# Reordering VectorE's work in a window-attention loop, taking GpSimd's inverse roots before its subtractions, and moving three normalizations to GpSimd

## The chip, the cores and the metric

The kernel runs on one core of a Trainium2 chip. The metric is the device time of one execution in microseconds (us); the median of three runs of the kernel before is 186.34 us. Five engines run their own instruction streams in order and meet only at semaphores: TensorE (matrix products; PE in the profile, PEld its weight loads), VectorE (DVE), ScalarE (ACT), GpSimd (POOL) and SyncE (SP), which here only issues transfers. An instruction that waits for a semaphore holds everything behind it on its own engine.

## The reference, cut to what matters

The input `x` has four images of 64 x 64 positions and 64 channels, all float32. Two blocks follow each other, each with a group normalization in front and a residual sum behind:

```python
def _gn(v, G=32, eps=1e-05):                  # groups of 2 channels, over all rows and columns
    g = v.reshape(B_, H_, W_, G, C_ // G)
    m = jnp.mean(g, axis=(1, 2, 4), keepdims=True)
    s = jnp.var(g, axis=(1, 2, 4), keepdims=True)
    return ((g - m) / jnp.sqrt(s + eps)).reshape(v.shape)
...
x = x + _L0_conv_ref(_gn(x), ...)   # shifted 8x8 windows, 2 heads of 32:
                                    # softmax(q k' * scale + rel_pos, masked) v, then W_out, b_out
x = x + _L1_conv_ref(_gn(x), ...)   # in each image row: f, g (8 wide), h (64 wide) from x;
                                    # sigmoid(f g') h
```

The second group normalization needs mean and variance of a whole image of the first block's output `x1`, so no row of an image can enter the second block before all of that image's rows have left the first.

## The kernel before, in words

**Layout.** Two images share the 128 partitions (64 channels each), so there are two pairs of images. A pair is cut into 8 chunks of 8 image rows (512 columns), so there are 16 chunks. All of `x` lies in one tile `image`, which the first block overwrites with `x1`.

**First block, one turn per chunk.** The loops over `i` on the four engines are software-pipelined. In turn `i` TensorE makes queries and keys of chunk i+2 (`queries_keys`, L463), transposes the scores of chunk i (`transpose_scores`, L512, one call for each half), makes the scores of chunk i+1 (`scores`, L484), transposes the outputs of chunk i-1 (`transpose_o`, L541), weighs the values of chunk i (`weigh_values`, L530, two halves), makes the values of chunk i+2 (`values`, L501) and projects the outputs of chunk i-1 (`project`, L551). In turns 1 to 3 it also transposes a late chunk of the input (`transpose_x`, L426), in the bank where the first half of the weighed values had been.

VectorE adds the position bias to the scores (`add_bias`, L894, two halves), finds the row maxima (`find_max`, L899), adds the projected outputs into `image` (`add_residual`, L918, three pieces), divides the weighed values by their sums (`normalize_o`, L905 and L907, a reciprocal and a product for each half), and collects statistics with `bn_stats`: of the last eight chunks of `x` in the first turns (`x_statistics`, L844), and of `x1` two turns after a chunk's attention (`x1_statistics`, L923). GpSimd subtracts the row maxima (`shift_scores`, L401, two halves) and applies the first group normalization to chunk i+3 (`normalize`, L373, three pieces). ScalarE copies, scales and takes exponentials.

**What waits for what.** TensorE's `transpose_scores(i, 0)` waits for GpSimd's `s_shifted` and for `x1_done` of chunk i-2, since the projection uses the bank of the transposed scores. `transpose_x` in turn i waits for `o_ready` of `normalize_o(i-1, 0)`. A normalization of a new pair needs a chain: VectorE's `group_moments` (L858, L861), one small product on TensorE (`group_moments`, L433, which also waits for that `o_ready`), VectorE's `group_variance` (L867, L868, L871), and GpSimd's `inverse_root`, eleven dependent instructions on one column (L380 to L390), with `make_shift` (L395) behind it. This is done for the second pair of `x` in turn 4 (`GN_X`), for the first pair of `x1` in turn 12 (`GN_X1`) and for the second pair of `x1` at the end.

In the kernel before, VectorE's turn runs: `normalize_o(i-1, 1)`, `x1_statistics(i-2)`, in two turns `group_variance`, in turn 13 a wait for the root and `normalize_x1` of chunks 0 and 1 (L928), `add_bias`, `find_max`, the statistics of `x`, in turns 3 and 11 `group_moments`, `add_residual(i-1)`, `normalize_o(i, 0)`. In turns 4 and 12 GpSimd subtracts the maxima first and then takes the root.

**Second block.** TensorE makes f, g (`project_fg`, L607), h (`project_h`, L623), the gates and the products for each chunk; VectorE normalizes chunk i+3 of `x1` into one of two `x1n` tiles, moves h and copies the output.

## Time and profile before

| | before |
|---|---|
| median of three runs (lowest, highest) | 186.34 us (185.55, 186.39) |
| profiled execution, its own time | 185.35 us |
| span of the profiled execution | 183.6 us |
| TensorE busy | 158.4 us, 86% of the span |
| VectorE busy | 133.2 us, 73% |
| ScalarE busy | 128.8 us, 70% |
| GpSimd busy | 77.7 us, 42% |
| granted TensorE clock, mean over the span | 0.995 of full speed |

The span is the stretch that the hardware profiler recorded, from the first to the last event of the core; 1.75 us of the execution's own time lie around it. The first block's turns run from about 27 to 126 us, the second block from about 131 us to the end. A turn is best followed from one start of `scores` (L484) to the next.

### The profile page before, as it was taken

How to read it: one execution, taken by the hardware profiler on the slowest of the kernel's cores; microseconds unless marked ns; L12 is line 12 of the kernel's file. 1: busy time of each engine (PE TensorE's matmuls, PEld its weight loads, DVE VectorE, ACT ScalarE, POOL GpSimd, SP SyncE). 2: the span in 40 equal slices, each digit the busy share in tenths (PEclk: the TensorE clock that was granted, in tenths of full speed). 3: DMA queues.
4: the chain of work that ended last, by engine and by line, in shares of the span. 5: the costliest groups of instructions: out<-in, count | busy, mean ns of one | idle time of the engine just before them, and what ended most of it. 6: DMA issues, size and time to landing. Idle time of an engine off the chain costs nothing.

```text
span 183.6 us, 8306 instructions
## 1 busy us (share of the span) xinstructions
PE 158.4 (86%) x3632; PEld 121.1 (66%) x3632; DVE 133.2 (73%) x313; ACT 128.8 (70%) x226; POOL 77.7 (42%) x153
## 2 busy tenths in 40 slices
PE   4968958969968999999999799588779999999890
PEld 4857747748656777777777577375556877778670
DVE  0457699697796988898888967797767666675541
ACT  2445778767674887787878668456956998999750
POOL 8999383370661686674457517234000500000000
PEclk9999999999999999999999999999999999999997
DMA  6998920000000000000000000000002443433424
GB/s 137 217 164 186 228 46 5 16 5 0 4 4 0 4 4 4 4 0 4 5 4 4 0 4 4 0 4 0 4 4 67 104 98 89 111 92 99 118 72 107
DMA packets 35764, 9.25 MB, mean 50 GB/s; under 512 B 35696, under 2 KB 35696, under 8 KB 35728
## 3 DMA queue, kind: packets, MB, share of 16 engines
q1 hardware_dynamic: 33296, 8.08, 20.7%
q10 hardware_dynamic: 2112, 0.52, 1.5%
q8 instruction: 29, 0.48, 1.1%
q0 software_dynamic: 320, 0.12, 0.4%
q14 instruction: 7, 0.06, 0.1%
HBM read 4.52 MB, written 4.19 MB: 47 GB/s over the span
## 4 chain that ended last, share of the span: by engine, by line
PE 54%; DVE 24%; SPq 6%; POOL 6%; DMA 4%; issue 3%; ACT 1%; DVEq 0%; POOLq 0%
PE s_bank L484 8%; DVE scores_s L894 6%; PE pt_bank L512 6%; SPq L279 6%; PE pt_bank L663 5%; PE qk_bank L463 5%; PE pt_bank L650 5%; PE o_bank L607 5%; DVE row_max L899 4%; DVE image L918 4%; PE qk_bank L623 4%; DMA x_in<-in_x_dram 4%; PE o_bank L530 4%; PE s_bank L637 3%; DVE stats L844 3%
## 5 line engine op out<-in xcount | busy, mean ns | idle before, releaser
L401 POOL TENSOR_TENSOR scores_s<-scores_s,row_max 128x512 f32<-128x512 f32 x32 | 32.9, 1048 | 47.9 <-DVE row_max L899 47.9
L894 DVE TENSOR_TENSOR scores_s<-s_bank,score_bias 128x512 f32<-128x512 f32 x32 | 20.7, 685 | 12.1 <-PE s_bank L484 11.9
L757 ACT ACTIVATE probs_t<-pt_bank 128x512 f32<-128x512 f32 x32 | 19.1, 596 | 10.0 <-PE pt_bank L512 10.0
L530 PEld LDWEIGHTS o_bank<-v_bd,probs_t 128*64 128x64 f32 x512 | 17.6, 137 | 9.0 <-issue 7.9
L742 ACT ACTIVATE k_bd<-qk_bank,bias_k_bd,head_mask 128x512 f32<-128x512 f32 x30 | 23.4, 783 | 0.0
L512 PE MATMUL pt_bank<-ident,scores_s 128*128 128x128 f32 x128 | 20.8, 285 | 2.3 <-DVE image L918 1.2
L530 PE MATMUL o_bank<-v_bd,probs_t 128*64 128x66 f32 x512 | 21.9, 228 | 0.7 <-ACT image L722 0.7
L738 ACT ACTIVATE q_t<-qk_bank,bias_qs 128x512 f32<-128x512 f32 x15 | 10.3, 687 | 16.4 <-PE qk_bank L463 16.4
L899 DVE TENSOR_REDUCE row_max<-scores_s 128x8 f32<-128x512 f32 x32 | 20.4, 676 | 0.1
L1008 DVE COPY y_out<-pt_bank 128x512 f32<-128x512 f32 x16 | 11.1, 691 | 12.1 <-PE pt_bank L663 10.9
L512 PEld LDWEIGHTS pt_bank<-ident,scores_s 128*128 128x128 f32 x128 | 13.5, 140 | 9.5 <-POOL scores_s L401 5.1
L918 DVE SCALAR_TENSOR_TENSOR image<-pt_bank,bias_o,image 128x256 f32<-128x256 f32 (+2 forms) x48 | 16.0, 387 | 3.9 <-PE pt_bank L551 3.8
L750 ACT ACTIVATE v_bd<-s_bank 64x512 f32<-64x512 f32 x28 | 16.8, 599 | 2.7 <-PE s_bank L501 2.4
L463 PE MATMUL qk_bank<-xn,w_qkv_bd 64*64 64x256 f32 x256 | 17.5, 388 | 1.3 <-DVE xn L885 1.2
L373 POOL TENSOR_SCALAR xn<-image,rstd,shift 128x32 f32<-128x32 f32 (+1 forms) x39 | 18.3, 483 | 0.1
L484 PE MATMUL s_bank<-k_bd,q_t 64*64 64x128 f32 x512 | 17.6, 275 | 0.0
L801 ACT ACTIVATE f_bd<-o_bank,bias_f_bd,batch_mask 128x256 f32<-128x256 f32 x28 | 14.3, 560 | 4.3 <-PE o_bank L607 3.7
L484 PEld LDWEIGHTS s_bank<-k_bd,q_t 64*64 64x64 f32 x512 | 13.9, 133 | 2.6 <-issue 2.5
L907 DVE TENSOR_TENSOR o_tok<-o_bank,rec_sum 128x256 f32<-128x256 f32 x32 | 13.6, 424 | 1.1
L806 ACT ACTIVATE g_bd<-o_bank,bias_fg 32x256 f32<-32x256 f32 x28 | 13.1, 466 | 0.7
L1000 DVE TENSOR_TENSOR h_tok<-qk_bank,bias_h 128x512 f32<-128x512 f32 x16 | 11.0, 689 | 3.3 <-PE qk_bank L623 3.3
L810 ACT ACTIVATE gate_t<-s_bank 128x512 f32<-128x512 f32 x16 | 9.6, 597 | 3.3 <-PE s_bank L637 3.0
(108 smaller groups left out, 294.1 us busy)
## 6 DMA issues: line engine op xcount, KB each, us to landing
out_dram<-y_out SPq DMA_DIRECT2D x28, 128.0 KB, 2.4
x_in<-in_x_dram SPq DMA_DIRECT2D x24, 128.0 KB, 3.4
x_in<-in_x_dram ACTq DMA_DIRECT2D x4, 128.0 KB, 4.3
x_in<-in_x_dram SPq DMA_DIRECT2D x8, 64.0 KB, 2.9
out_dram<-y_out SPq DMA_DIRECT2D x8, 64.0 KB, 2.0
rel_run<-in_L_conv_rel_pos_dram POOLq DMA_DIRECT2D x4, 28.2 KB, 5.5
bias_qkv<-in_L_conv_b_qkv_dram POOLq DMA_DIRECT2D x6, 0.2 KB, 2.8
w_qkv_bd<-in_L_conv_W_qkv_dram SPq DMA_DIRECT2D x2, 48.0 KB, 3.0
```

The lines of the kernel that those rows point to most:

```text
L373: pool.tensor_scalar(dst, src, rstd[0][:, pair:pair + 1], shift[:, pair:pair + 1], ALU.mult, ALU.add).then_inc(xn_ready, 1)
L401: pool.tensor_tensor(p, p, row_max[i % 2][:, half].unsqueeze(2).to_broadcast([P, NW, Q]), ALU.subtract).then_inc(s_shifted, 1)
L463: last = pe.matmul(qk_bank[half * HALF:(half + 1) * HALF, b, t * HT:(t + 1) * HT], w_qkv_bd[rows, t, rows], xn[i % 2][rows, half * HT:(hal ...
L484: last = pe.matmul(by_window[b * Q:(b + 1) * Q, half, n // 2, n % 2], q_t[i % 2][rows, b, n], k_bd[i % 2][rows, b, n], start=True, stop=True)
L512: last = pe.transpose(pt_bank[:, half, n * P:(n + 1) * P], scores_s[i % 2][:, half, 2 * n:2 * n + 2].rearrange("p w2 k -> p (w2 k)"), iden ...
L530: last = pe.matmul(by_window[t2 * Q:(t2 + 1) * Q, :, b, h], probs_t[i % 2][:, half, t2 * HEADS + h, b * Q:(b + 1) * Q], v_bd[i % V_BUFS][: ...
L742: act.activation(k_bd[i % 2][:, :, :, h], qk_bank[:, :, HT:T].rearrange("p b (w k) -> p b w k", k=Q), ACT.Identity, bias=bias_k_bd[:, h:h ...
L750: act.activation(v_bd[i % V_BUFS][half].rearrange("p b t h w d -> p b (t h) w d")[:, :, :, w2, 0:D], values[half, :, 0:HT].rearrange("p b ...
L757: act.activation(probs_t[i % 2][:, half].rearrange("p t q -> p (t q)"), pt_bank[:, half], ACT.Exp).then_inc(exp_done, 1)
L894: dve.tensor_tensor(scores_s[i % 2][:, half].rearrange("p (t2 w) k -> p t2 (w k)", t2=2), s_bank[:, half].rearrange("p (t2 x) -> p t2 x", ...
L899: dve.tensor_reduce(row_max[i % 2][:, half], scores_s[i % 2][:, half], AX_X, ALU.max).then_inc(max_ready, 1)
L918: dve.scalar_tensor_tensor(out=into, in0=of, scalar=bias_o[:, :], in1=into, op0=ALU.add, op1=ALU.add).then_inc(x1_done, 1)
```

## The change

VectorE's turn is put into another order: after the maxima comes `normalize_o(i, 0)`, then `add_residual(i-1)`, then the statistics of `x` and `group_moments`. The eight statistics of `x` are spread 4, 2, 1, 1 over turns 0 to 3 (before 3, 3, 1, 1). The two small instructions that make `bias_f_bd` move from turn 11 to turn 4. On TensorE the small product of turns 4 and 12 moves from the head of the turn to the place behind `transpose_scores(i, 0)`. On GpSimd the root and `make_shift` of turns 4 and 12 move ahead of the subtractions of that turn; `make_shift` is now also made for `x1`. Chunks 0 to 2 of `x1` are normalized by GpSimd, one in each of turns 13 and 14 ahead of the subtractions and one after the last turn, with a semaphore of their own (`x1n_first`); VectorE's three calls and its wait for the root go away. There are three `x1n` tiles instead of two.

```diff
+        X_STATISTICS = {0: (ROWS, ROWS + 1, ROWS + 2, ROWS + 4), 1: (ROWS + 3, ROWS + 5), 2: (ROWS + 6,), 3: (ROWS + 7,)}
...
-            def make_shift(p):
-
-                pool.wait_ge(gn_rooted, p + 1)
-                pool.tensor_scalar(shift[:, p:p + 1], group_mean[0][:, p:p + 1], rstd[0][:, p:p + 1], -1.0, ALU.mult,
+            def make_shift(n, p):
+
+                pool.wait_ge(gn_rooted, PAIRS * n + p + 1)
+                pool.tensor_scalar(shift[n][:, p:p + 1], group_mean[n][:, p:p + 1], rstd[n][:, p:p + 1], -1.0, ALU.mult,
                                    ALU.mult).then_inc(shift_made, 1)
+
+            def normalize_x1(i):
+
+                pool.wait_ge(shift_made, PAIRS + 1)
+                pool.tensor_scalar(x1n[i][:, :].rearrange("p (s r x) -> p s r x", s=2, x=W),
+                                   chunk(image, i).rearrange("p (r s x) -> p s r x", s=2, x=W), rstd[1][:, 0:1], shift[1][:, 0:1],
+                                   ALU.mult, ALU.add).then_inc(x1n_first, 1)
...
             for i in range(CHUNKS - 1):
                 if i + 3 < CHUNKS:
                     normalize(i + 3)
+                if i in (GN_X, GN_X1):
+                    n, p = (0, 1) if i == GN_X else (1, 0)
+                    inverse_root(n, p)
+                    make_shift(n, p)
+                elif i > GN_X1:
+                    normalize_x1(i - GN_X1 - 1)
                 for half in range(2):
                     shift_scores(i + 1, half)
-                if i == GN_X:
-                    inverse_root(0, 1)
-                    make_shift(1)
-                elif i == GN_X1:
-                    inverse_root(1, 0)
+            normalize_x1(2)
             inverse_root(1, 1)
...
-                if i in (GN_X, GN_X1):
-                    pe.wait_ge(o_ready, 2 * i - 1)
-                    group_moments(*((0, 1) if i == GN_X else (1, 0)))
                 queries_keys(i + 2)
                 if 0 < i < LOADS:
                     pe.wait_ge(o_ready, 2 * i - 1)
                     transpose_x(CHUNKS - LOADS + i)
                 if i:
                     transpose_scores(i, 0)
+                if i in (GN_X, GN_X1):
+                    pe.wait_ge(o_ready, 2 * i - 1)
+                    group_moments(*((0, 1) if i == GN_X else (1, 0)))
                 scores(i + 1)
...
+            def x1_normalized(i):
+                if i < X1N_FIRST:
+                    pe.wait_ge(x1n_first, i + 1)
+                else:
+                    pe.wait_ge(x1n_ready, i - X1N_FIRST + 1)
...
-                if i == GN_X1 + 1:
-                    dve.wait_ge(gn_rooted, PAIRS + 1)
-                    normalize_x1(0)
-                    normalize_x1(1)
                 add_bias(i + 1, 0)
                 add_bias(i + 1, 1)
                 find_max(i + 1, 0)
                 find_max(i + 1, 1)
-                if i == 0:
-                    x_statistics(ROWS)
-                    x_statistics(ROWS + 1)
-                elif i == 1:
-                    x_statistics(ROWS + 2)
-                    x_statistics(ROWS + 3)
-                    dve.wait_ge(params_out, PARAMS_OUT)
-                if i < LOADS:
-                    x_statistics(CHUNKS - LOADS + i)
+                normalize_o(i, 0)
+                if i:
+                    if i == 1:
+                        dve.wait_ge(params_out, PARAMS_OUT)
+                    add_residual(i - 1)
+                for n in X_STATISTICS.get(i, ()):
+                    x_statistics(n)
                 if i in (GN_X - 1, GN_X1 - 1):
                     group_moments(*((0, 1) if i == GN_X - 1 else (1, 0)))
-                if i:
-                    add_residual(i - 1)
-                normalize_o(i, 0)
-                if i == GN_X1 - 1:
+                if i == LOADS:
                     dve.wait_ge(batch_set, 1)
...
             normalize_o(i, 1)
             move_h(0)
-            normalize_x1(2)
             add_residual(i)
```

## Rows read from the trace of the kernel before

**Rows 1.** Waits: who waited for whom, us in total, times, longest us.

```profile
PE o_bank L433 <- DVE o_tok L907: 3.6, 2, 2.3
DVE x1n L928 <- POOL rstd L390: 2.0, 1, 2.0
```

**Rows 2.** Timeline, turns 7 and 8: start us, us, engine, line, operation [idle before <-releaser].

```profile
75.89 1.10 PE L484 MATMUL s_bank<-k_bd,q_t 64*64 64x128 f32 x32
77.06 1.29 DVE L894 TENSOR_TENSOR scores_s<-s_bank,score_bias 128x512 f32<-128x512 f32 x2 [0.51 <-PE s_bank L484]
78.27 1.27 DVE L899 TENSOR_REDUCE row_max<-scores_s 128x8 f32<-128x512 f32 x2
79.76 1.00 DVE L918 SCALAR_TENSOR_TENSOR image<-pt_bank,bias_o,image 128x256 f32<-128x256 f32 x3 [0.23 <-PE pt_bank L551]
80.68 0.20 DVE L905 RECIPROCAL rec_sum<-o_bank 128x8 f32<-128x8 f32 x1
81.25 0.20 DVE L905 RECIPROCAL rec_sum<-o_bank 128x8 f32<-128x8 f32 x1
81.26 0.42 PEld L512 LDWEIGHTS pt_bank<-ident,scores_s 128*128 128x128 f32 x4 [0.39 <-POOL scores_s L401]
81.85 1.10 PE L484 MATMUL s_bank<-k_bd,q_t 64*64 64x128 f32 x32
```

**Rows 3.** Timeline of turns 1 to 3.

```profile
33.34 0.42 PEld L426 LDWEIGHTS o_bank<-ident,x_in 128*128 128x128 f32 x4 [0.74 <-DVE o_tok L907]
37.92 1.87 DVE L844 BATCH_NORM_STATS2 stats<-image 128x6 f32<-128x512 f32 x3
41.31 0.43 PEld L426 LDWEIGHTS o_bank<-ident,x_in 128*128 128x128 f32 x4 [1.97 <-DVE o_tok L907]
48.12 0.43 PEld L426 LDWEIGHTS o_bank<-ident,x_in 128*128 128x128 f32 x4 [0.79 <-DVE o_tok L907]
49.14 1.10 PE L484 MATMUL s_bank<-k_bd,q_t 64*64 64x128 f32 x32
```

**Rows 4.** Timeline of turns 3 to 6, with the root of the second pair.

```profile
52.28 2.04 POOL L401 TENSOR_TENSOR scores_s<-scores_s,row_max 128x512 f32<-128x512 f32 x2 [3.37 <-DVE row_max L899]
53.83 0.51 DVE L861 TENSOR_TENSOR mean_var<-mean_var 128x1 f32<-128x1 f32 x1
56.91 0.14 DVE L867 COPY group_mean<-o_bank 128x1 f32<-128x1 f32 x1
57.10 0.15 DVE L871 TENSOR_TENSOR group_sq<-group_mean 128x1 f32<-128x1 f32 x1
62.94 0.19 POOL L380 TENSOR_TENSOR root_var<-group_sq 128x1 f32<-128x1 f32 x1
66.50 0.26 POOL L395 TENSOR_SCALAR shift<-group_mean,rstd 128x1 f32<-128x1 f32 x1
69.93 1.10 PE L484 MATMUL s_bank<-k_bd,q_t 64*64 64x128 f32 x32
```

**Rows 5.** Timeline of turns 11 to 15, with the root of x1's first pair.

```profile
99.73 1.10 PE L484 MATMUL s_bank<-k_bd,q_t 64*64 64x128 f32 x32
103.69 0.23 DVE L861 TENSOR_TENSOR mean_var<-mean_var 128x1 f32<-128x1 f32 x1
113.35 1.10 PE L484 MATMUL s_bank<-k_bd,q_t 64*64 64x128 f32 x32
119.47 1.00 DVE L918 SCALAR_TENSOR_TENSOR image<-pt_bank,bias_o,image 128x256 f32<-128x256 f32 x3
120.59 0.42 PEld L512 LDWEIGHTS pt_bank<-ident,scores_s 128*128 128x128 f32 x4 [0.71 <-POOL scores_s L401]
126.13 0.42 PEld L512 LDWEIGHTS pt_bank<-ident,scores_s 128*128 128x128 f32 x4 [0.71 <-issue]
```

**Rows 6.** Groups by line and shape, GpSimd: busy us, mean ns, idle before.

```profile
L373 POOL TENSOR_SCALAR xn<-image,rstd,shift 128x448 f32<-128x448 f32 x13 | 9.3, 717 | 0.1
L373 POOL TENSOR_SCALAR xn<-image,rstd,shift 128x32 f32<-128x32 f32 x26 | 9.2, 366 | 0.0
```

More of the change, by code:

```diff
@@ L63, in shifted_window_then_row_attention @@
     V_BUFS = 3
+    X1N_BUFS = 3
+    X1N_FIRST = 3
     assert 2 * C == P and T == 512 and HEADS * Q == P and K <= KP and CHUNKS % UNROLL == 0 and ROWS % UNROLL == 0
@@ L141, in shifted_window_then_row_attention @@
         root_var, root_err = sb("root_var", [P, 1]), sb("root_err", [P, 1])
-        shift = sb("shift", [P, PAIRS])
+        shift = [sb(f"shift{n}", [P, PAIRS]) for n in range(2)]
         x_in = [sb(f"x_in{n}", [P, RP, 2, C]) for n in range(SLOTS)]
@@ L157, in shifted_window_then_row_attention @@
         o_t = [sb(f"o_t{u}", [P, 2, HT]) for u in range(2)]
-        x1n = [sb(f"x1n{u}", [P, T]) for u in range(2)]
+        x1n = [sb(f"x1n{u}", [P, T]) for u in range(X1N_BUFS)]
         f_bd = [sb(f"f_bd{u}", [P, 2, 2, 2, W]) for u in range(2)]
@@ L234, in shifted_window_then_row_attention @@
         x1_stats = sem("x1_stats")
-        x1n_ready = sem("x1n_ready")
+        x1n_first, x1n_ready = sem("x1n_first"), sem("x1n_ready")
         fg_done, fg_moved = sem("fg_done"), sem("fg_moved")
@@ L372, in normalize @@
                 for src, dst in windows(chunk(image, i), xn[u][:, :]):
-                    pool.tensor_scalar(dst, src, rstd[0][:, pair:pair + 1], shift[:, pair:pair + 1],
+                    pool.tensor_scalar(dst, src, rstd[0][:, pair:pair + 1], shift[0][:, pair:pair + 1],
                                        ALU.mult, ALU.add).then_inc(xn_ready, 1)
@@ L595, in _ @@
                 weigh_values(i, 1)
+            def x1_normalized(i):
[3 more added lines that the diff above has]
+                    pe.wait_ge(x1n_ready, i - X1N_FIRST + 1)
             def project_fg(i):
-                pe.wait_ge(x1n_ready, i + 1)
+                x1_normalized(i)
                 if i == 2:
@@ L604, in project_fg @@
                     pe.wait_ge(fg_moved, FG_PARTS * (i - 1))
-                rows = x1n[i % 2][:, :].rearrange("c (s p x) -> c p s x", s=2, p=2)
+                rows = x1n[i % X1N_BUFS][:, :].rearrange("c (s p x) -> c p s x", s=2, p=2)
                 for p in range(2):
@@ L611, in project_h @@
             def project_h(i):
-                pe.wait_ge(x1n_ready, i + 1)
+                x1_normalized(i)
                 if i:
@@ L622, in project_h @@
                             at = t * P + q * W
-                            last = pe.matmul(h_bank[q * W:(q + 1) * W, b, t * C:(t + 1) * C], x1n[i % 2][rows, at:at + W],
+                            last = pe.matmul(h_bank[q * W:(q + 1) * W, b, t * C:(t + 1) * C], x1n[i % X1N_BUFS][rows, at:at + W],
                                              w_h[rows, rows], start=True, stop=True)
@@ L927, in normalize_x1 @@
                 pair = i // ROWS
-                dve.tensor_scalar(x1n[i % 2][:, :].rearrange("p (s r x) -> p s r x", s=2, x=W),
+                dve.tensor_scalar(x1n[i % X1N_BUFS][:, :].rearrange("p (s r x) -> p s r x", s=2, x=W),
                                   chunk(image, i).rearrange("p (r s x) -> p s r x", s=2, x=W), group_mean[1][:, pair:pair + 1], rstd[1][:, pair:pair + 1],
@@ L933, in _ @@
             normalize(1)
-            dve.scalar_tensor_tensor(out=shift[:, 0:1], in0=group_mean[0][:, 0:1], scalar=-1.0, in1=rstd[0][:, 0:1],
+            dve.scalar_tensor_tensor(out=shift[0][:, 0:1], in0=group_mean[0][:, 0:1], scalar=-1.0, in1=rstd[0][:, 0:1],
                                      op0=ALU.mult, op1=ALU.mult).then_inc(shift_made, 1)
```

## The prediction

> **What bounds the kernel now.** I read the table of busy shares first: TensorE is busy for most of the span and nobody else is near it, so what can be won is time in which TensorE stands still. The list of waits says where [rows 1]: it waits for VectorE's normalized outputs ahead of the small product of turns 4 and 12, and VectorE itself waits 2.0 us for GpSimd's root. The timeline then shows what a turn costs when nothing is wrong. Turns 7 and 8 start their scores at 75.89 and 81.85, so a turn takes 5.96 us, filled by TensorE [rows 2]. I measure everything from a start of scores, s. Additions begin at s+1.17 and maxima at s+2.38; a stage of VectorE begins about 0.08 us before the one ahead of it ends (80.76 against 80.68), so VectorE is free at s+3.57. It waits 0.23 us for the projection, adds the residual until s+4.87, and spends 0.57 us on a half of the outputs (80.68 to 81.25). TensorE starts the next transposition at s+5.37 and the next scores 0.59 us after that [rows 2].
>
> Against 5.96 us the long turns stand out: between the scores at 49.14 and at 69.93, three turns, there are 20.79 us instead of 17.88; the two from 99.73 to 113.35 take 13.62 instead of 11.92 [rows 4, 5]. In turns 1 to 3 the gap ahead of the transposed input is longer than the usual 0.39 us [rows 2, 3]. The second block is untouched by most of this, and I count nothing there.
>
> **The change part by part.**
>
> *Outputs ahead of residuals and statistics, turns 0 to 3.* The gaps ahead of `transpose_x` are 0.74, 1.97 and 0.79 us [rows 3]. Their excess over 0.39 is 0.35 + 1.58 + 0.40 = **2.33 us**. After the change the awaited half is ready at about s+4.2, over a us before TensorE asks at s+5.37, so all of it should go. What is late next is VectorE's tail: three statistics take 1.79 us (37.92 to the next start 0.08 us before 39.79), so 0.60 each [rows 3]. In turn 1 VectorE ends the residual at s+5.14, then has two statistics (1.20), a half of the outputs (0.57) and a statistic of x1 (0.60): free at s+7.43. The next additions can't start before s+7.56, as a turn with an input transposition is 0.43 us longer (48.12 to 49.14 is 1.02 where 81.26 to 81.85 is 0.59) [rows 2, 3]. Hidden, with 0.13 us to spare; without that cover each late statistic costs up to 0.60.
>
> *The same swap in every other turn.* The residual now starts at 3.57 + 0.57 = s+4.14 and ends at s+5.14 instead of s+4.87. Where TensorE truly waited for it, the weights were loaded 0.12 us after its end (119.47 + 1.00 to 120.59) [rows 5]. That makes s+5.26 against s+5.37: hidden, with 0.11 us to spare. I cost it at nothing; the bounds are a gain of nothing and a loss of some 0.2 us per turn. The projection's wait of 0.23 us disappears behind the outputs.
>
> *Turns 4 to 6: product and root.* `group_moments` now follows the residual and one statistic. Statistic and aggregate took 53.83 - 49.14 - 3.57 = 1.12 us [rows 4], so the squared mean (L861) starts at 5.06 + 1.12 = s+6.18. This instruction took 0.51 us in turn 3 and 0.23 in turn 11 for a single column, and ended each time with a GpSimd subtraction: at 54.34, where two subtractions end at 54.32, and at 103.92, where the first of a pair that starts as in turn 3 at s+3.14 and takes 1.02 ends at 103.89 [rows 4, 5]. So I let it end with the GpSimd piece that it meets. GpSimd normalizes after its subtractions, from s+5.18, in pieces of 0.72 and twice 0.37 us [rows 6]: L861 falls at the end of the second piece and ends at s+6.33, or at s+6.65 if the third holds it too. From there: half of the outputs (start 6.25, + 0.57), statistic of x1 (+ 0.60), `group_variance` in 0.34 (56.91 to 57.25), about 0.1 to GpSimd: s+7.85. Root and shift took 62.94 to 66.76, 3.82 us [rows 4]: s+11.67. Then the first subtraction (1.02), 0.1 to TensorE, 0.59 to the scores: s+13.38. TensorE alone would be there earlier: product at about s+6.4, scores 0.4 later (an estimate), next transposition 5.37 later at s+12.2 against s+12.8 that the root allows. So the root, taken ahead, shows for 0.6 us, which the old order paid later as a late normalization. One more plain turn gives s+19.34 against 20.79: **1.45 us**, or 1.13 if the third piece holds L861. The two instructions for `bias_f_bd` that come into turn 4 lie in VectorE's wait for the next scores (their inputs are long there), and TensorE's product no longer waits at the head of the turn.
>
> *Turns 11 to 13.* No statistic of x here: L861 starts at s+5.06 + 0.39 = 5.45, in the piece of 0.72 us from 5.18, and ends at 5.91. The same chain gives `group_variance` done at 7.34, root done at 11.25, scores at s+12.96 against 13.62: **0.66 us**.
>
> The Trainium skill (SBUF — State Buffer, Who interferes with whom) says that a VectorE instruction with two SBUF inputs contends with a GpSimd instruction that reads SBUF, and that the later one blocks for a whole instruction; the trace agrees with 0.51 and 0.23 us as told. Without that rule L861 would end 0.3 us sooner in turn 11 and the gain would be 0.96 instead of 0.66.
>
> *Turn 13: normalizations to GpSimd.* VectorE loses the 2.0 us wait and two instructions; GpSimd gets one call, bounded by 0.82 us (0.72 scaled from 448 to 512 columns) and 1.02 (a subtraction of that size) [rows 4, 6]. GpSimd ends its late subtractions at about s+0.4 and needs the next maxima at s+3.14, so the call is hidden. Then the residual is the last wait: the transposition falls from 120.59 - 113.35 = 7.24 to s+5.26 [rows 5]: **1.98 us**. There are no queries and keys any more to fill the time.
>
> *Turn 14.* For the same reason the swap is bare: from transposition to transposition 126.13 - 120.59 = 5.54 before [rows 5], now 0.59 + 5.26 = 5.85: **a loss of 0.31 us**. Chunk 2's normalization leaves VectorE's tail; the projection behind it waits for ScalarE's copy, and I count nothing. The third `x1n` tile costs no time.
>
> Sum: 2.33 + 1.45 + 0.66 + 1.98 - 0.31 = **6.11 us**. Against the profiled execution's 185.35 us that is 179.2; the median before is 0.99 above that execution, so against it 180.2.
>
> **The rivals.**
>
> 1. *The residual becomes the wait of every turn.* The spare 0.11 us rests on one latency. Were it some 0.2 us worse in nine plain turns, 1.8 us come back: 182.0. For it: the wait is bare in turns 14 and 15 already. Against it: the offsets repeat turn after turn.
> 2. *VectorE's tail takes over in turns 0 to 3.* Four statistics in turn 0 and two in turn 1 leave 0.13 us of cover; if they push the additions, up to all of 2.33 us returns: 182.5. That includes the case that the reordering does not lift the waits as it says.
> 3. *The root on the scores' path, slower than before.* Eleven dependent instructions now stand ahead of the subtractions twice. In turn 4 and in turn 12 each further us of root is a us of span. If VectorE's larger work beside it stretched the root from 3.82 to over 6.9 us, the gain of 6.11 would be gone; at 8 us, which is twice 4.2 more, the time would be 180.2 + 8.4 = 188.6. Against it: the root of rows 4 ran beside outputs, statistics, additions and maxima too.
>
> **How the numbers follow.** Forecast 0.70, rival 1 0.14, rival 2 0.12, rival 3 0.04. The range takes the rivals 1 and 2 in at the top, 182.6; at the bottom 178.7: 0.3 without the block in turn 11, 0.4 for chunk 2's place in the tail (an estimate: less than a VectorE statistic), 0.8 as the lowest of the three runs lies that far under the median. A measurement tells some 0.5% (0.9 us) from no change. Faster 0.94; same 0.03, where several rivals meet; slower 0.03.
>
> **What would show it.** Right: no excess ahead of L426 in turns 1 to 3; scores start 13.4 us apart over the turns with the first root, and the transposition ahead of the second of these waits for GpSimd; L861 ends with a GpSimd piece; no VectorE wait for the root; plain turns still 5.96 us. Wrong: plain turns above 6.0 us with TensorE waiting for L918, additions in turns 1 and 2 that start late with VectorE busy before them, or a root above 3.9 us.

## The result, and the profile after

| | before | after |
|---|---|---|
| median (lowest, highest) | 186.37 us (185.55, 187.89) | 177.48 us (176.58, 179.81) |
| ratio after / before | | 0.9498 [0.9414, 0.9582] |
| profiled execution, its own time | 185.35 us | 177.36 us |
| span | 183.6 us | 175.6 us |

The change gains 8.9 us between medians, where 6.11 were predicted; 177.48 lies below the range (178.7 to 182.6). In two later measurements the ratio was 0.9591 and 0.9592 (below). Ratios leave out executions more than 1.5% above the fastest of their kernel, medians take all in.

In the changed kernel `scores` is L498, `transpose_scores` L526, the small product L447, `transpose_x` L440, `add_residual` L938, the squared mean L881, the second block's `project_fg` L627, `project_h` L643 and residual transposition L670; on GpSimd the root runs from L385 to `make_shift` at L400, and the normalization of `x1` is L406. The page's first part:

```profile
PE 156.1 (89%) x3632; PEld 119.3 (68%) x3632; DVE 131.3 (75%) x310; ACT 128.9 (73%) x226; POOL 80.4 (46%) x157
```

TensorE has 2.3 us less of busy time in a span that is 8.0 us shorter, so most of the gain is time in which it stood still. From its list of waits:

```profile
PE pt_bank L526 <- POOL scores_s L413: 4.3, 5, 1.5
...
PE o_bank L447 <- DVE mean_var L881: 0.4, 1, 0.4
```

The 3.6 us ahead of the small product [rows 1] are 0.4 now, and VectorE's wait for the root is gone. What took their place is the transposition's wait for GpSimd, 0.54 us each in turns 5 and 13, as foreseen; of the rest of its 4.3 us, 1.47 stand in turn 0 (1.15 before), and 0.85 and 0.89 in turns 14 and 15, where the residual ends last, as shown below. Turns 1 to 3, weight loads of `transpose_x` in the timeline (the answer to [rows 3]):

```profile
32.87 0.42 PEld L440 LDWEIGHTS o_bank<-ident,x_in 128*128 128x128 f32 x4 [0.39 <-issue]
39.27 0.42 PEld L440 LDWEIGHTS o_bank<-ident,x_in 128*128 128x128 f32 x4 [0.39 <-issue]
45.66 0.42 PEld L440 LDWEIGHTS o_bank<-ident,x_in 128*128 128x128 f32 x4 [0.39 <-issue]
```

All three gaps are the plain 0.39 us. Turns 3 to 6 with the first root (the answer to [rows 4]):

```profile
46.69 1.10 PE L498 MATMUL s_bank<-k_bd,q_t 64*64 64x128 f32 x32
51.85 1.42 POOL L378 TENSOR_SCALAR xn<-image,rstd,shift 128x448 f32<-128x448 f32 x3
52.86 0.16 DVE L881 TENSOR_TENSOR mean_var<-mean_var 128x1 f32<-128x1 f32 x1
54.53 0.19 POOL L385 TENSOR_TENSOR root_var<-group_sq 128x1 f32<-128x1 f32 x1 [1.26 <-DVE group_sq L891]
58.12 0.26 POOL L400 TENSOR_SCALAR shift<-group_mean,rstd 128x1 f32<-128x1 f32 x1
58.34 2.04 POOL L413 TENSOR_TENSOR scores_s<-scores_s,row_max 128x512 f32<-128x512 f32 x2
58.67 0.73 DVE L1007 TENSOR_SCALAR bias_f_bd<-batch_mask,bias_fg 128x2 f32<-128x2 f32 x1
59.43 0.42 PEld L526 LDWEIGHTS pt_bank<-ident,scores_s 128*128 128x128 f32 x4 [0.99 <-POOL scores_s L413]
60.02 1.10 PE L498 MATMUL s_bank<-k_bd,q_t 64*64 64x128 f32 x32
65.98 1.10 PE L498 MATMUL s_bank<-k_bd,q_t 64*64 64x128 f32 x32
```

L881 ends 6.33 us after the scores and the root starts at 7.84 (6.33 and 7.85 predicted). But no piece of GpSimd's normalization held it here: L881 took 0.16 us and ended at 53.02, the second piece at 52.92 and the third at 53.27. Root and shift take 3.85 (3.82); two turns later the scores stand at 13.33 (13.38). Turns 11 to 15 (the answer to [rows 5]):

```profile
95.78 1.10 PE L498 MATMUL s_bank<-k_bd,q_t 64*64 64x128 f32 x32
100.95 1.42 POOL L378 TENSOR_SCALAR xn<-image,rstd,shift 128x448 f32<-128x448 f32 x3
101.22 0.45 DVE L881 TENSOR_TENSOR mean_var<-mean_var 128x1 f32<-128x1 f32 x1
108.67 1.10 PE L498 MATMUL s_bank<-k_bd,q_t 64*64 64x128 f32 x32
109.02 0.77 POOL L406 TENSOR_SCALAR x1n<-image,rstd,shift 128x512 f32<-128x512 f32 x1
112.81 0.99 DVE L938 SCALAR_TENSOR_TENSOR image<-pt_bank,bias_o,image 128x256 f32<-128x256 f32 x3
113.91 0.42 PEld L526 LDWEIGHTS pt_bank<-ident,scores_s 128*128 128x128 f32 x4 [0.96 <-POOL scores_s L413]
119.74 0.42 PEld L526 LDWEIGHTS pt_bank<-ident,scores_s 128*128 128x128 f32 x4 [1.00 <-POOL scores_s L413]
```

Here L881 is held to 101.67, the end of GpSimd's 448-column piece (100.95 + 0.72). The transposition at 113.91 comes 0.11 us after the residual's end. Its row names GpSimd, whose second subtraction ends at 113.85; but in the kernel it waits for the first alone, which ended at 112.83. And a plain turn (the answer to [rows 2]):

```profile
71.94 1.10 PE L498 MATMUL s_bank<-k_bd,q_t 64*64 64x128 f32 x32
76.07 0.99 DVE L938 SCALAR_TENSOR_TENSOR image<-pt_bank,bias_o,image 128x256 f32<-128x256 f32 x3
77.31 0.42 PEld L526 LDWEIGHTS pt_bank<-ident,scores_s 128*128 128x128 f32 x4 [0.39 <-POOL scores_s L413]
77.90 1.10 PE L498 MATMUL s_bank<-k_bd,q_t 64*64 64x128 f32 x32
```

Still 5.96 us; the residual starts at 4.13 and the transposition at 5.37. Term by term, between the two profiles (the scores of chunk 1 from their first weight load, the others from their first product):

| stretch | predicted gain | before | after | gain |
|---|---|---|---|---|
| up to the scores of chunk 1 | 0 | 27.12 | 27.01 | 0.11 |
| scores of chunk 1 to 4 | 2.33 | 22.02 | 19.68 | 2.34 |
| scores 4 to 7 | 1.45 | 20.79 | 19.29 | 1.50 |
| scores 7 to 12 | 0 | 29.80 | 29.80 | 0 |
| scores 12 to 14 | 0.66 | 13.62 | 12.89 | 0.73 |
| scores 14 to the transposition of turn 14 | 1.98 | 7.24 | 5.24 | 2.00 |
| from there to that of turn 15 | -0.31 | 5.54 | 5.83 | -0.29 |
| from there to the end | 0 | 57.5 | 55.9 | 1.6 |
| sum | 6.11 | 183.6 | 175.6 | 8.0 |

The first block gained 6.39 us, the second 1.6 where I had counted nothing. There the kernel before has pauses of TensorE that no semaphore ends. The longest, in its timeline:

```profile
171.63 0.64 PE L623 MATMUL qk_bank<-w_h,x1n 64*64 64x64 f32 x32
173.00 0.65 PE L607 MATMUL o_bank<-x1n,w_fg 128*64 128x256 f32 x4 [0.73 <-issue]
```

and the same place in the changed kernel:

```profile
164.27 0.64 PE L643 MATMUL qk_bank<-w_h,x1n 64*64 64x64 f32 x32
164.84 0.65 PE L627 MATMUL o_bank<-x1n,w_fg 128*64 128x256 f32 x4
```

From the first to the last transposition of a residual there are 41.94 us before and 40.38 after: 1.56 us. And 8.0 is still 0.9 short of the medians, since the median before lies 1.02 above its profiled execution, that after 0.12.

### The profile page after: what moved, and what is told of

It reads as the page before. It is cut to its first block, busy times and chain, and to the rows that moved or that the text cites. A ratio compares the mean times of both kernels' runs of the same rounds, so it can differ in the third digit from the quotient of the medians.

```text
span 175.6 us, 8307 instructions
## 1 busy us (share of the span) xinstructions
PE 156.1 (89%) x3632; PEld 119.3 (68%) x3632; DVE 131.3 (75%) x310; ACT 128.9 (73%) x226; POOL 80.4 (46%) x157
## 4 chain that ended last, share of the span: by engine, by line
PE 62%; DVE 17%; POOL 7%; SPq 3%; issue 3%; DMA 3%; ACT 2%; DVEq 0%; POOLq 0%
PE s_bank L498 8%; PE pt_bank L526 8%; PE qk_bank L477 6%; PE o_bank L544 6%; PE pt_bank L683 5%; PE pt_bank L670 5%; PE o_bank L627 4%; PE qk_bank L643 4%; DVE scores_s L914 4%; POOL scores_s L413 3%; SPq L284 3%; PE s_bank L657 3%; PE s_bank L515 3%; DVE row_max L919 3%; PE pt_bank L565 3%
## 5 line engine op out<-in xcount | busy, mean ns | idle before, releaser
L526 PE MATMUL pt_bank<-ident,scores_s 128*128 128x128 f32 x128 | 20.7, 285 | 4.3 <-POOL scores_s L413 4.3
L526 PEld LDWEIGHTS pt_bank<-ident,scores_s 128*128 128x128 f32 x128 | 13.5, 140 | 11.6 <-POOL scores_s L413 8.6
L498 PE MATMUL s_bank<-k_bd,q_t 64*64 64x128 f32 x512 | 17.6, 275 | 0.2 <-issue 0.2
L938 DVE SCALAR_TENSOR_TENSOR image<-pt_bank,bias_o,image 128x256 f32<-128x256 f32 (+2 forms) x48 | 15.9, 386 | 2.1 <-PE pt_bank L565 2.1
L498 PEld LDWEIGHTS s_bank<-k_bd,q_t 64*64 64x64 f32 x512 | 13.9, 133 | 2.6 <-issue 2.4
```

The lines of the kernel that those rows point to most:

```text
L498: last = pe.matmul(by_window[b * Q:(b + 1) * Q, half, n // 2, n % 2], q_t[i % 2][rows, b, n], k_bd[i % 2][rows, b, n], start=True, stop=True)
L526: last = pe.transpose(pt_bank[:, half, n * P:(n + 1) * P], scores_s[i % 2][:, half, 2 * n:2 * n + 2].rearrange("p w2 k -> p (w2 k)"), iden ...
L938: dve.scalar_tensor_tensor(out=into, in0=of, scalar=bias_o[:, :], in1=into, op0=ALU.add, op1=ALU.add).then_inc(x1_done, 1)
```

## The experiments

**What the runs were to settle.** Theory 1: the path gained what the prediction says, and the rest is two things that the first profile shows in part or not at all: pauses in the second block, and a half TensorE clock behind long stalls. Theory 2, the rival: the change gained more on the path. And do the parts cost what I booked for them?

Medians in us and mean granted clocks as shares of full speed, on four chips, A to D, with the kernel before on each.

| chip | kernel | median (lowest to highest) | ratio to before | mean clock of the executions |
|---|---|---|---|---|
| A | before | 186.73 (184.81 to 189.33) | | 0.968 to 0.995 |
| A | outputs_first | 186.34 (184.01 to 188.09) | 0.9954 [0.9894, 1.0013] | 0.968 to 0.981 |
| A | root_first | 183.88 (180.90 to 185.44) | 0.9836 [0.9770, 0.9901] | 0.975 to 1.0 |
| A | root_behind | 177.03 (176.16 to 179.94) | 0.9503 [0.9419, 0.9587] | 0.983 to 1.0 |
| B | before | 186.71 (183.46 to 188.46) | | 0.966 to 0.998 |
| B | after_again | 178.13 (176.95 to 179.62) | 0.9591 [0.9527, 0.9656] | 0.987 to 0.999 |
| B | before_filled | 186.42 (185.43 to 189.23) | 1.0041 [0.9992, 1.0089] | 0.984 to 1.0 |
| B | residual_first_late | 176.87 (175.55 to 177.71) | 0.9533 [0.9468, 0.9597] | 0.984 to 0.996 |
| B | half_stores | 185.81 (182.91 to 186.90) | 0.9962 [0.9877, 1.0047] | 0.969 to 1.0 |
| C | before | 187.65 (183.18 to 189.97) | | 0.966 to 1.0 |
| C | before_filled_less | 184.22 (183.70 to 185.73) | 0.9997 [0.9948, 1.0045] | 0.990 to 1.0 |
| C | late_filled | 176.34 (175.69 to 177.51) | 0.9579 [0.9515, 0.9642] | 0.992 to 1.0 |
| C | product_at_head | 182.05 (180.90 to 184.19) | 0.9867 [0.9733, 1.0001] | 0.975 to 0.989 |
| C | after_more_loads | 186.68 (183.77 to 187.57) | 1.0050 [0.9964, 1.0136] | 0.975 to 0.990 |
| D | before | 186.99 (185.51 to 189.45) | | 0.967 to 0.991 |
| D | before_filled_second | 184.14 (183.81 to 185.30) | 0.9876 [0.9828, 0.9925] | 0.991 to 1.0 |
| D | outputs_first_filled | 184.31 (182.11 to 185.95) | 0.9841 [0.9782, 0.9901] | 0.972 to 0.994 |
| D | after_third | 179.02 (178.47 to 179.32) | 0.9592 [0.9555, 0.9629] | 0.984 to 0.996 |
| D | late_filled_second | 176.72 (175.53 to 785.98) | 0.9458 [0.9406, 0.9510] | 0.998 to 1.0 |

**The kernel before, a second profile** (185.75 us in one execution).

> The kernel before, unchanged, profiled a second time. In the first profile TensorE paused in the second block between instructions that wait for nobody (at 152.3, 160.4, 168.4, 172.2 and 176.9 us, 1.6 us together beyond the usual 2.70 us per chunk), where the changed kernel's profile has no such pause. Theory A, the pauses belong to the kernel before: they stand here at the same instructions, 1.2 to 2.5 us together. Theory B, they fall by chance in some executions of either kernel: here at other instructions, or 0 to 1 us or over 3 us together. The first block comes out the same by both: three turns in 20.8 us from the scores of chunk 4, and two turns in 13.6 us from the scores of chunk 12.

Up to the scores of chunk 14 the turns repeat to 0.05 us (scores 4 to 7 in 20.83, 12 to 14 in 13.61). The next one takes 8.31 us instead of 7.82: behind the stall of turn 13 the granted clock was 0.50 from 119.7 to 123.1. The pauses stand behind the same weight loads of TensorE, counted from its first: 2827, 3330, 3456 and 3582 (in the first profile 3078 too). They seem to belong to places in the instruction stream, not to what the kernel does there.

**VectorE's order alone** (outputs_first). In the kernel before, only this:

```diff
+                normalize_o(i, 0)
                 if i:
...
                     add_residual(i - 1)
-                normalize_o(i, 0)
+                for n in X_STATISTICS.get(i, ()):
+                    x_statistics(n)
```

> The kernel before with VectorE's new order alone (outputs, then residual, then statistics of x and moments; statistics spread 4, 2, 1, 1). By the terms of the prediction: turns 0 to 3 gain 2.3 us; the small product of turn 4 comes 0.3 us sooner and that of turn 12 some 0.2 us later, as it still stands at the head of the turn; in turns 13 and 14 the swap costs 0.4 and 0.3 us. Sum 1.7 us faster than before (ratio 0.991). The rival, that VectorE's order alone carries most of the gain, expects 4 us or more (ratio under 0.98).

Scores 1 to 4 take 19.68 us, so the 2.34 are there; the median hardly moves. In turn 4 of its profile the granted clock falls right behind a stall from 1.00 to 0.50, the lower of its two levels (windows: busy us and count of each engine, then granted clock, DMA share, GB/s; TensorE is the first):

```profile
51.00:53.00 2.00, 0.26 (x10) 0.12 (x4) 1.94 (x6) 0.52 (x1) 2.00 (x4) 1.00 0.00 0
54.00:56.50 2.50, 2.50 (x20) 1.21 (x12) 0.60 (x4) 0.69 (x1) 0.00 (x0) 0.50 0.00 0
```

and queries and keys take 1.98 us instead of 1.09. The kernel before, in its profiled execution, stood as long in the same turn and kept the clock:

```profile
53.50:55.80 2.30, 0.06 (x3) 0.00 (x0) 2.23 (x8) 0.32 (x1) 2.21 (x4) 1.00 0.00 0
56.00:58.00 2.00, 2.00 (x30) 1.30 (x34) 1.25 (x5) 0.65 (x2) 0.00 (x0) 1.00 0.00 0
```

So the half clock strikes some executions and not others; before_again, the same kernel, met it in turn 13. The Trainium skill (TensorE: Matmul & The Clock Gate, HAM oscillation — how this bites in real kernels) tells of a kernel whose clock falls at each wait between its stretches of work. The trace agrees on the fall, with 1.98 against 1.09 us, and not on each wait: the kernel before kept its clock in the profile just shown.

**The root ahead alone** (in the kernel before, `inverse_root` and `make_shift` ahead of `shift_scores` in turns 4 and 12).

> The kernel before with GpSimd's root ahead of the subtractions in turns 4 and 12 alone; chunks 0 to 2 of x1 are still normalized by VectorE. Since the old order of TensorE and VectorE has the variance early in the turn, the root fits ahead of the maxima: the subtraction starts some 0.2 us late and holds nobody. Turns 4 to 6 gain 0.2 us, VectorE's wait for the root in turn 13 goes: 2.0 us. Sum 2.2 us faster (ratio 0.988). The rival, that the root ahead of the subtractions holds the scores here as it does in the changed kernel, expects turns 4 and 12 to be 0.6 us longer each and 1 us in all (ratio 0.995).

2.85 us between medians, 2.2 expected. VectorE's wait for the root is gone, and the transposition of turn 14 comes 5.13 us after the scores instead of 7.24. Here the root holds nobody: in turn 12 the first subtraction starts 3.29 us after the scores instead of 3.14 [rows 4], and the next scores still follow after 5.96 us. The 0.2 us expected of turns 4 to 6 can't be read from this profile: its clock was at half from 56.6 to 60.0, and scores 4 to 7 took 22.15 us.

**The root put back behind the subtractions in the changed kernel** (root_behind).

```diff
+                for half in range(2):
+                    shift_scores(i + 1, half)
                 if i in (GN_X, GN_X1):
...
-                for half in range(2):
-                    shift_scores(i + 1, half)
```

> The changed kernel with the root of turns 4 and 12 put back behind the subtractions; everything else as changed, GpSimd still normalizes chunks 0 to 2. The prediction took the root ahead as a help that shows for 0.6 us on TensorE. Theory A: with the other parts of the change in place the root ahead only costs, since behind the subtractions it ends in time for the next normalization (1.3 us per root from the wait of the transposition that vanishes, less what comes back): turns 4 to 6 come to 18.8 us instead of 19.3 and the two turns from the scores of chunk 12 to 12.3 instead of 12.9, 1.0 us faster than the changed kernel. Theory B: the late root holds the normalization of chunk 8 and, in turn 13, the subtraction of chunk 14, by more than it saves: 1 to 2 us slower than the changed kernel.

```profile
55.62 1.10 PE L498 MATMUL s_bank<-k_bd,q_t 64*64 64x128 f32 x32
61.58 1.10 PE L498 MATMUL s_bank<-k_bd,q_t 64*64 64x128 f32 x32
67.79 1.10 PE L498 MATMUL s_bank<-k_bd,q_t 64*64 64x128 f32 x32
```

Turn 5 takes 5.96 us (6.57 in the changed kernel), turn 6 takes 6.21 (5.96), and scores 12 to 14 12.28 (12.89). So the root ahead costs 0.35 + 0.61 = 0.96 us once VectorE's chain is early, while it gains in the old order: on the path it is a part of the change that no longer pays. The times don't settle it, with a ratio of 0.9503 [0.9419, 0.9587] against 0.9498 to 0.9592 for the changed kernel.

**The small product put back at the head of the turn, in the changed kernel** (product_at_head).

```diff
+                if i in (GN_X, GN_X1):
+                    pe.wait_ge(o_ready, 2 * i - 1)
+                    group_moments(*((0, 1) if i == GN_X else (1, 0)))
                 queries_keys(i + 2)
```

> The changed kernel with TensorE's small product of turns 4 and 12 at the head of the turn, as in the kernel before. VectorE's mean and variance come as late as in the changed kernel (ready about 6.4 us after the scores), so TensorE stands at the product with queries and keys, transposition and scores queued behind it. By the prediction's working the product then sets the next scores: product at s+6.4, queries and keys 1.03, transposition 0.6, so scores 4 to 5 in some 8.1 instead of 6.76 us, with the root no longer showing in the turn after; scores 4 to 6 in 14.3 (13.3 in the changed kernel), 12 to 14 in 13.9 (12.9): 1.9 us slower than the changed kernel, ratio to the kernel before 0.966. Rival: the root sets the pace anyway, so the product's place is worth nothing, 4 to 6 in 13.3.

```profile
PE o_bank L447 <- DVE mean_var L881: 3.7, 2, 2.1
```

Scores 4 to 6 take 14.33 us, as worked out. Scores 12 to 14 take 15.44 instead of the expected 13.9: behind the second stall the clock was at half here too. The median lies 3.0 to 4.6 us above those of the changed kernel (177.48 to 179.02, not measured on this chip), more than the 1.9 of the path; the half clock can be the rest. The new order of VectorE pays in full only with this move, which is a part of why outputs_first alone falls short.

**The changed kernel twice more.**

> The changed kernel once more. In the first block every theory expects the terms of the first profile again: scores 4 to 7 in 19.3 us, 12 to 14 in 12.9, transpositions 14 to 15 5.83. The theories differ in the second block. Chance theory: TensorE's pauses of 0.2 to 1.2 us without a releaser come back at the weight loads where the kernel before has them (2827, 3330, 3456, 3582), since TensorE issues the same instructions, and project_h(2) to the end takes 45 to 46.5 us instead of 44.23. Phase theory: the change keeps them away, 44.2 us again. Clock theory (for the medians): in the kernel before TensorE stands 2 us and more in turns 4 and 13, and in some executions its clock halves behind these stalls; with the stalls gone the executions of the changed kernel should have mean granted clocks of 0.99 and above where those of the kernel before lie between 0.97 and 0.995, and the gain between medians (8.9 us) should exceed that between two executions at the full clock.

> The changed kernel beside the two with idle matmuls. If the half clock made up what its median gained beyond the path, it lies 6.6 us (the sum of the path's terms in the profile, within 0.7 for the pauses in the second block) under before_filled_second, at some 177.6 us. If the change gained more on the path than the profile's terms show: 8 us and more.

All turns repeat to 0.03 us. The pauses are back: behind weight load 2827 (0.51 us) in the first, 3330 and 3456 (0.38 and 1.09) in the second; from first to last residual transposition 41.25 and 41.90 us instead of 40.38. The chance theory holds: the first profile had none by chance. Mean clocks of 0.987 and 0.984 occur too, below the expected 0.99, so the changed kernel is not free of the half clock. after_third lies only 5.1 us under before_filled_second, not the expected 6.6; the pauses of the two profiles account for 1.0 of the 1.5.

**More and fewer transfers beside the second block.** One kernel stores half of the output (the other half is left out), the other loads unused chunks of `x` beside each pair of stores:

```diff
-                for dram, sbuf in pieces(out_rows, y_out[u], i // ROWS, i % ROWS):
+                for dram, sbuf in pieces(out_rows, y_out[u], i // ROWS, i % ROWS, (0,)):
```

```diff
+                for dram, sbuf in pieces(x_rows, x_in[n], 0, 1):
+                    sp.dma_start(sbuf, dram).then_inc(idle_landed[n], 16)
```

> The kernel before, storing only the first image of each pair in the second block (half of the output is left out). Contention theory of the pauses without a releaser: TensorE's next block of 16 KB of instructions arrives late because output stores hold the DMA engines; with half of the stores the fetches start and land earlier, the pauses at weight loads 2827, 3078, 3330, 3456 are gone or under 0.1 us each, and project_h(2) to the end takes 44.2 us instead of 45.6; 1.4 us faster, ratio 0.992. Rival, the fetch is late by itself: the pauses stay (0.2 to 0.9 us) and the time is that of the kernel before within 0.4 us.

> The changed kernel with one more chunk of x loaded beside each pair of stores in the second block, into tiles that nobody reads any more. Contention theory of TensorE's pauses without a releaser: the transfers hold the DMA engines when the next 16 KB of instructions are fetched, fetches start later, and the pauses grow: some 2 us and more together, at weight loads 2827, 3078, 3330 and 3456, where the changed kernel had 0 and 0.9 us; 1 to 2 us slower. Rival, fetches are late by chance whatever else the DMA engines move: 0 to 1.7 us together and the time of the changed kernel within 0.6 us.

With half of the stores the stretch takes 40.41 us, no pause; since the changed kernel did that once with all of them, this one profile proves little, and the time moved by less than its interval (0.9962 [0.9877, 1.0047]). With the loads it takes 47.78 us, and TensorE pauses at every boundary. Three of six such lines of its timeline:

```profile
152.14 0.40 PE L691 MATMUL pt_bank<-h_tok,gate_t 64*64 64x64 f32 x12 [0.54 <-issue]
156.78 0.62 PE L651 MATMUL qk_bank<-w_h,x1n 64*64 64x64 f32 x25 [0.91 <-issue]
171.54 0.65 PE L635 MATMUL o_bank<-x1n,w_fg 128*64 128x256 f32 x4 [1.84 <-issue]
```

Not all of its 9 us are pauses: VectorE also waits 15.5 us in all for stores to free the output tiles, 0.8 in the changed kernel. What a pause hangs on is in the transfers of the instruction queue (a line of the changed kernel's page: transfers, MB, share of the DMA engines' span):

```profile
q8 instruction: 29, 0.48, 1.2%
```

0.48 MB in 29 transfers is 16 KB each, and the boundaries lie 125 or 126 weight loads, with as many matmuls, apart. I set each boundary's last landing beside the time at which TensorE went on, for eight boundaries in each of the twelve profiles whose TensorE has the same number of instructions. Six of the 96:

```
kernel            boundary at load   pause us   block landed   TensorE goes on   difference
before                 3456            0.81        171.52          173.00           1.49
after_again            2827            0.51        144.84          146.28           1.44
root_behind            3456            1.16        166.45          167.77           1.31
after_more_loads       3456            1.92        170.19          171.55           1.35
after                  3330            none        159.78          161.27           1.49
after                  3204            none        155.28          157.98           2.70
```

At the 35 boundaries where TensorE paused over 0.1 us it went on 1.20 to 1.61 us after a landing; at the others it ran on 1.30 us or more behind the landing. So the pause is a late block of instructions. The Trainium skill (Runtime: NRT & Kernel Launch, Instruction fetch mechanics) says that instructions are refilled in blocks of 16 KiB by a queue of the engine's own while the block before runs, and that crossing a boundary is "mostly hidden". The trace agrees on the block; hidden it was in one profile of three of the changed kernel.

**Idle matmuls in the stalls of the kernel before.** They change no wait, only what TensorE does meanwhile: 16 and 9 of 128x128 in turns 4 and 13, then 7 and 5.

```diff
+                if i == GN_X:
+                    fill_stall(i + 2, 7)
...
+                if i == GN_X1 + 1:
+                    fill_stall(i + 3, 5)
```

> The kernel before, with idle matmuls laid into TensorE's two longest stalls (16 of 128x128 ahead of the product of turn 4, 9 ahead of the values of turn 13), their results unused; each takes some 0.12 us, so both groups end before what TensorE waits for. Clock theory: nothing on the path of the work changes, but TensorE no longer stands still, the half clock behind these stalls is gone, and the median falls by 1.0 to 1.5 us against the kernel before, mean granted clocks 0.985 and above. Rival, the stalls don't matter for the clock: median as before within 0.5 us, the clocks scatter from 0.97 to 0.995 as before. If the added instructions cost time themselves: up to 0.5 us slower.

> The kernel before with idle matmuls in TensorE's two longest stalls again, but 7 and 5 of them instead of 16 and 9, since each took 0.24 us and not the 0.12 I had taken. They now take 1.7 and 1.2 us and end before the work that TensorE waits for. Expected in the profile: scores 4 to 5 in 8.66 us as in the kernel before (9.85 with the 16), transposition of turn 14 7.24 us after the scores. Clock theory: the half clock behind these stalls is gone in nearly all executions, mean granted clocks 0.985 and above, and the median falls by 1.5 to 2.5 us, ratio 0.987 to 0.992. Rival, the clock costs nothing that the median shows: ratio 1.00.

> The kernel before with 7 and 5 idle matmuls in TensorE's stalls of turns 4 and 13, on the same chip as the next three. Clock theory: mean granted clocks 0.99 and above, median 184.2 us, 2 us and more under the kernel before. Otherwise: the median of the kernel before.

Sixteen were too many: each takes 0.24 us, not 0.12, and scores 4 to 5 took 9.85 us instead of 8.66; what the clock gave they took. With 7 and 5 the turns are those of the kernel before (8.66; 7.31 from the scores to the transposition of turn 14), TensorE is busy in the stall and keeps its clock:

```profile
53.50:55.80 2.30, 2.13 (x28) 1.87 (x22) 2.20 (x8) 0.61 (x1) 2.30 (x5) 1.00 0.00 0
56.00:58.00 2.00, 1.82 (x22) 1.23 (x22) 1.52 (x7) 0.34 (x1) 0.03 (x1) 1.00 0.00 0
```

The medians fall by 3.4 and 2.9 us, more than the 1.5 to 2.5 expected, with no execution below a clock of 0.990. The fastest executions stay where they were (183.7 against 183.2 on chip C): the half clock is a loss of most executions of the kernel before, not of all. The ratio shows the gain on chip D (0.9876) and not on chip C (0.9997, as the rival has it), where these fastest executions set it.

How much of this is the clock can be estimated. A straight line through the 76 executions of the kernel before on the four chips gives 1.24 us for each 0.01 of mean clock. The median of the clocks rises from 0.981 to 0.997 on chip C and from 0.976 to 0.999 on chip D, which makes 2.0 and 2.9 us. A rival for the rest is the pauses: the added instructions shift the boundaries of the blocks, and from first to last residual transposition these two profiles take 40.39 and 40.94 us, those of the kernel before 41.94 and 41.59.

**The same idle matmuls under VectorE's new order.**

> VectorE's new order alone (as in outputs_first), with the same 7 and 5 idle matmuls in the stalls of turns 4 and 13. The order alone had shown its 2.34 us in turns 1 to 3 but only 0.4 us between medians, with granted clocks of 0.968 to 0.981. Clock theory: with the stalls filled the half clock is gone (0.99 and above) and the order's gain shows: 1.7 us under before_filled_second, some 182.5 us. Rival, the order gives its gain back elsewhere on the path: no more than 0.5 us under before_filled_second.

Missed: 184.31, not 182.5, and clocks down to 0.972. The reason is in its profile. I had filled turns 4 and 13, and this order also lengthens the stall of turn 12, behind which the clock fell:

```profile
100.00:104.00 4.00, 2.38 (x68) 1.75 (x62) 3.86 (x14) 1.70 (x3) 3.45 (x5) 1.00 0.00 0
105.00:107.50 2.50, 2.50 (x36) 1.84 (x35) 0.04 (x1) 1.49 (x3) 0.00 (x0) 0.50 0.00 0
```

The next turn took 7.09 us instead of 5.96. Its fastest execution (182.11, clock 0.994) lies 1.7 us under that of before_filled_second, as the path says. The median lies 0.2 above it, as the rival has it; whether the order alone gains at the full clock stays open.

**A version that beats both.** The changed kernel with the root behind the subtractions, and in turns 13 and 14 the residual ahead of the outputs; then also 2 + 3 idle matmuls around the first transposition of scores:

```diff
+                if i > GN_X1:
+                    add_residual(i - 1)
                 normalize_o(i, 0)
-                if i:
+                if 0 < i <= GN_X1:
```

> The changed kernel with two things taken back where they cost: GpSimd's root of turns 4 and 12 stands behind its subtractions again, and in turns 13 and 14 VectorE adds the residual ahead of the half of the outputs. Prediction's own terms: the root ahead shows for 0.6 us in turn 4 and a like amount in turn 12, and the swap costs 0.31 us in each turn that has no queries and keys to cover it. So scores 4 to 7 in 18.9 us (19.3 in the changed kernel), 12 to 14 in 12.3 (12.9), transposition of turn 14 5.0 us after the scores (5.24), transpositions 14 to 15 in 5.54 (5.83): 1.5 us faster than the changed kernel, ratio to the kernel before 0.942. Rival: the turns are bound by TensorE there and nothing changes, 0.95.

> The changed kernel with root and residual taken back where they cost (as in residual_first_late) and 2 + 3 idle matmuls of 0.24 us each in TensorE's stalls of turn 0, around the first transposition of scores. Clock theory: the half clock of turns 0 to 1 (scores 0 to 1 in 8.50 us instead of 6.88) is gone, all turns as in residual_first_late otherwise, and the median falls by up to 1.2 us, to some 175.8, ratio 0.943. If the idle matmuls come late: scores 0 to 1 above 6.9 us at the full clock and no gain.

> The changed kernel with root and residual taken back where they cost and 2 + 3 idle matmuls around the first transposition of scores, beside the changed kernel on the same chip. From its profile: 1.5 us gained in turns 5, 13, 14 and 15, 0.38 lost ahead of the scores of chunk 1: 1.1 us under the changed kernel, more where the half clock came between the first turns, less (0.5) if pauses in the second block happen to be longer.

Scores 4 to 7 take 18.89 us, 12 to 14 12.28, the transposition of turn 14 comes at 4.99, and the next one 5.54 later; each as expected. Between medians it is 1.26 us on one chip, where the intervals of the two ratios overlap. The residual now has the last word by name:

```profile
PE pt_bank L526 <- DVE image L938: 1.2, 2, 0.6
```

Its profile has a half clock as well, in turn 1 (scores 1 to 2 in 8.50 us; the expectation of late_filled wrongly says 0 to 1). With the idle matmuls the clocks stay at 0.992 and above, at a price of 0.38 us ahead of the scores of chunk 1, and the kernel lies 2.3 us under after_third on the same chip, 0.9458 [0.9406, 0.9510] against 0.9592 [0.9555, 0.9629]. That is more than the 1.1 of the path; the median clocks of 0.999 against 0.992 would give 0.9 by the line above. One execution of late_filled_second took 786 us, for a reason that stays open; it was the profiled one, so its profile isn't read.

## Why the prediction was wrong, point by point

The turns of the first block gained 0.28 us more than the 6.11. The miss of some 2.7 us (177.48 against 180.2) lies for the rest in two steps: 1.6 us in the second block and 0.9 in the distance between median and profiled execution.

- **Turns 0 to 3** (2.33): 2.34. The cover of 0.13 us held; rival 2 fell.
- **The swap in plain turns** (nothing): nothing, 5.96 us, the transposition at 5.37; rival 1 fell.
- **Turns 4 to 6** (1.45): 1.50. The root started when it should, and turn 5 waited for it. But that a GpSimd piece ends L881 missed: in turn 3 nothing held it, and 6.33 came out by luck, as the assumed hold added nothing to its own 0.16 us (6.18 + 0.16). That the root shows for 0.6 us is what root_behind took away (0.61). Rival 3 fell: 3.85 us of root, not 6.9.
- **Turns 11 to 13** (0.66): 0.73. Here L881 was held until GpSimd's piece ended, 0.45 us. That agrees with the rule of the Trainium skill (SBUF — State Buffer, Who interferes with whom).
- **Turns 13 and 14** (1.98, -0.31): 2.00, -0.29. GpSimd's normalization took 0.77 us, under its lower bound of 0.82; it was hidden anyway.
- **"The second block is untouched by most of this, and I count nothing there"** failed. The change left its usual chunk period of 2.70 us as it was, but the execution that I summed against carried 1.56 us of pauses there, and the one it was compared with none. I took what one execution showed for a constant. They come with any of these kernels, 0 to 2.3 us in a profile. The prediction read past them: the profile before had them as waits for "issue", in chunk periods of up to 3.50 us beside the usual 2.70.
- **"The median before is 0.99 above that execution, so against it 180.2"** failed too. I carried this distance over as if it would stay. The runs put it down mostly to the half clock behind the stalls of turns 4 and 13, which the profiled execution (0.995) happened to escape: with those stalls filled and the path unchanged, the median before falls by 2.9 to 3.4 us, some 2.0 to 2.9 of it by the clock (the estimate above). The change shortens these stalls, and most of the distance goes with them: the median clock is 0.976 to 0.984 for the kernel before on the four chips and 0.992 to 0.994 in the three measurements of the changed one, worth 1.0 to 2.2 us by the estimate above. For the executions behind 186.34 itself no clock is on record. The range had nothing for that: its lower end allowed 0.8 for the spread of the runs and 0.7 for two terms of the path.

By size: 6.39 us come from the turns; the rest of 8.89, 8.58 and 7.97 us between the medians of three measurements is shared by the clock and by pauses (1.56 and 1.21 us in two profiles of the kernel before, 0, 0.87 and 1.52 in three of the changed one). In what parts, for one pair of medians, the runs don't settle.

## What to carry to other kernels

A long stall of TensorE can cost more than its length, as the clock may halve behind it in some executions; when a change removes such stalls, don't carry the distance between median and profile over. Read idle time marked "issue" in the stretches that a change doesn't touch, and ask whether one execution's pauses there are a constant. A part that pays alone (the root ahead) can cost once another part has made its chain early, so take the parts back one at a time.

## What I had not expected of the hardware

- TensorE stands up to 1.9 us at boundaries of 16 KB of instructions when the next block lands late; it went on 1.20 to 1.61 us after a landing, and further loads made it pause at all eight boundaries of the second block.
- A two-column `tensor_scalar` on VectorE (L1007) took 0.73 us, ending at 59.40 with GpSimd's first subtraction (58.34 + 1.04); in the kernel before the same instruction took 0.23.
- GpSimd's normalization of 512 columns in one piece takes 0.77 us, little more than its 448-column piece with another layout (0.72).
